# A graph layer and a mixture of experts over 10,000 nodes on one core: the first groups in another order

## The chip, the core and the metric

The kernel runs on one core of one Trainium2 chip. The metric is the device time of one execution in microseconds. Five engines each have an instruction queue of their own: TensorE (PE in the profile, its weight loads PEld), VectorE (DVE), ScalarE (ACT), GpSimd (POOL) and SyncE (SP), which here only issues DMAs. They meet at semaphores.

## The reference

`x` is 10,000 x 512 in float32; `src` and `dst` hold 2,500 edges, sorted by `dst`. What is computed, cut to what matters:

```python
z = layernorm(x)                                  # no scale, no shift
deg = edges that leave a node + 1; dis = 1/sqrt(deg)
h = z @ W.T + b
g = sum over edges (and a loop at each node) of dis[src] * dis[dst] * h[src], into dst
x = x + relu(g)
t = layernorm(x)
gate = softmax(t @ gate_w.T); the 4 largest of 16 are kept and normalised by a softmax
x = x + sum over the kept experts of gate_e * (gelu(t @ w1_e + b1_e) @ w2_e + b2_e)
      + the mean of two shared experts of the same form
```

All 16 experts are computed for every node, and the gate weighs their hidden rows (16 x 32 columns).

## The kernel before

Node rows lie 125 to a tile; four such tiles (J = 4) are a group of 500 nodes, and there are 20 groups (G). Every product is made of three matmuls of split operands (hi by hi, hi by lo, lo by hi), so "z_hi", "z_low", "xn_hi", "xn_low", "h_high" and "h_low" are copies and subtractions on ACT and DVE that make the parts.

The kernel has an edge stage, a start and a loop. The edge stage (to about 106 us) gathers the source rows of the edges, normalises them, sums those of one destination and writes the sums to a table in memory in four pieces (`write_sums`). For each group g the pipeline then is: `stats1` (row statistics, DVE), `ln1` (their reciprocal root, twelve tiny GpSimd operations), `scale1` (normalised rows into `z_tile`, ACT), an indirect DMA from GpSimd that fetches the table's rows for nodes with edges into `u_tile` (`fetch`; it skips the other rows, so `rows_for` clears the tile first), `add_edges` (DVE adds them to `z_tile`), a transpose, `gnn` (12 matmuls per tile), `residual1` (relu, residual and new statistics, DVE), `ln2` (GpSimd), `scale2` (into `xn_tile`, ACT), a transpose, `ffn1` (60 matmuls and the gate), `gate_probs` and `gate_combine` (DVE), `spread_comb` and `weigh` (gate weights times hidden rows), `ffn2` (56 matmuls), `residual2` and the store.

The order is written out by hand for each engine. `first()` holds the start: groups 0 and 1 up to `gnn`, then the transposes of z for group 2 and of xn for group 0, all by TensorE into two PSUM banks (`turn_z`, `turn_xn`). Then `body(g)` runs 18 times: on TensorE it does `ffn1(g)`, `gnn(g+2)` and `ffn2(g)`. From group 3 for z and group 1 for xn the transposes go another way: DVE turns 32 x 32 blocks into one shared tile, `blocks` (`z_turn`, `x_turn`), and 16 DMAs on SP's queue move the blocks to their places (`move_z`, `move_x`), after which ACT and DVE make the hi and lo parts (`z_high`, `z_rest`, `x_high`, `x_rest`). The tile is shared by both, so `x_turn(g+2)` waits for the moves of z(g+3) and `z_turn(g+3)` for those of x(g+1). In `body` DVE's order before is: `stats1(g+3)`, `gate_probs(g)`, `shared_low`, `gate_combine(g)`, `add_edges(g+3)`, `z_turn(g+3)`, `comb_low` (the gate's low part, which `spread_comb` waits for), then the residuals and `weigh`, `residual2(g,0)`, `x_rest(g+1)`, `residual2(g,1)`, `x_turn(g+2)`, two more `residual2`, `z_rest(g+3)`.

## Time and profile before

| | |
|---|---|
| median of three runs | 959.53 us (958.49 to 959.65) |
| the profiled execution | 958.81 us, of which span 957.1 us |
| busy share | PE 92%, DVE 80%, ACT 44%, POOL 40% |
| chain that ended last | PE 86%, POOL 5%, DVE 5%, issue 3% |
| mean granted clock of TensorE | 0.955 |

Busy time counts from an instruction's start to its end. A matmul's end is modelled, and matmuls overlap, so in a run of matmuls the distance from one start to the next tells what one costs. "Idle before <- X" names what ended an engine's wait. PEclk is the granted clock: 1.00 is 2.4 GHz and 0.50 is 1.2 GHz.

### The profile page before, as it was taken

To read this page: it belongs to the slowest core of one execution; us is meant where nothing else is said; L and a number is where in the kernel's file an instruction comes from. 1 tells how busy PE (TensorE), PEld (TensorE's weight loads), DVE (VectorE), ACT (ScalarE), POOL (GpSimd) and SP (SyncE) were. 2 spreads that over 40 slices of the span, in tenths; PEclk is the share of its full clock that TensorE was granted. 3 is DMA by queue.
4 is the path that set the end of the run, shared out by engine and by line. 5 is a ranking of instruction groups with operands and counts; after the bars stand their busy time and mean duration, and the time that the engine had idled before them with its cause. 6 is when DMAs were issued, how large, how long until landed. Compare 5 with 4: busy or idle time off the path is not lost.

```text
span 957.1 us, 12380 instructions
## 1 busy us (share of the span) xinstructions
PE 875.9 (92%) x3936; PEld 710.7 (74%) x3936; DVE 766.5 (80%) x1695; ACT 421.1 (44%) x716; POOL 387.1 (40%) x705
## 2 busy tenths in 40 slices
PE   5367467799999999999999999999999999999998
PEld 4246355688888887888888888888788887888876
DVE  6767847698897988979889798897988979876663
ACT  3273233545454454544545444454444454443431
POOL 8888757642342423434234242343432434110100
PEclk9597877799999999999999999999999999999999
DMA  6855270224353443534435335363353533321302
GB/s 165 186 143 149 68 170 12 45 62 129 74 150 73 127 130 74 151 75 119 132 75 154 93 96 136 70 159 90 96 139 73 152 91 95 98 65 57 87 10 76
DMA packets 74904, 99.22 MB, mean 104 GB/s; under 512 B 44083, under 2 KB 44083, under 8 KB 69840
## 3 DMA queue, kind: packets, MB, share of 16 engines
q1 hardware_dynamic: 49080, 89.01, 35.8%
q0 software_dynamic: 25760, 9.42, 4.8%
q8 instruction: 31, 0.51, 0.2%
q14 instruction: 33, 0.27, 0.1%
HBM read 55.06 MB, written 25.60 MB: 84 GB/s over the span
## 4 chain that ended last, share of the span: by engine, by line
PE 86%; POOL 5%; DVE 5%; issue 3%; DMA 1%; ACT 0%; POOLq 0%; DVEq 0%
PE ps L1471 28%; PE ps L1433 24%; PE ps L1509 23%; PE ps L1502 4%; POOL x_tile L444 2%; PE ps L1528 2%; PE ps L1364 1%; PE ps L1439 1%; PE ps L1517 1%; DVE z_tile L1039 1%; DVE same L867 1%; PE ps L1407 1%; DMA sums<-edge_sums,prior_row 0%; POOL u_tile L530 0%; PE ps L1336 0%
## 5 line engine op out<-in xcount | busy, mean ns | idle before, releaser
L505 POOL TENSOR_TENSOR sc<-st 125x4 f32<-125x4 f32 x40 | 11.0, 275 | 321.6 <-DVE st L1033 196.2
L1509 PE MATMUL ps<-w_lo,h_hi 128*125 128x512 f32 x320 | 126.1, 394 | 0.0
L1509 PE MATMUL ps<-w_hi,h_hi 128*125 128x512 f32 x320 | 126.0, 394 | 0.0
L1509 PE MATMUL ps<-w_hi,h_lo 128*125 128x512 f32 x320 | 125.9, 394 | 0.0
L530 POOL DMA_INDIRECT u_tile<-edge_sums,row_idx x80 | 107.7, 1346 | 35.7 <-issue 35.7
L1096 DVE TENSOR_TENSOR x_tile<-ps,x_tile 125x512 f32<-125x512 f32 x80 | 54.4, 683 | 77.5 <-PE ps L1509 75.3
L1471 PE MATMUL ps<-xT_hi,w_hi 128*128 128x500 f32 x380 | 107.0, 395 | 1.4 <-DVE xT_lo L1077 1.4
L674 ACT ACTIVATE xn_tile<-x_tile,sc 125x512 f32<-125x512 f32 x80 | 58.7, 805 | 101.6 <-POOL sc L556 95.4
L1471 PE MATMUL ps<-xT_hi,w_lo 128*128 128x500 f32 x380 | 102.5, 392 | 0.0
L1471 PE MATMUL ps<-xT_lo,w_hi 128*128 128x500 f32 x380 | 102.1, 390 | 0.0
L711 ACT ACTIVATE h_hi<-hid 128x500 fp32r<-128x500 f32 x80 | 48.5, 625 | 121.4 <-DVE hid L1101 117.6
L1433 PE MATMUL ps<-wg_hi,zT_lo 128*125 128x512 f32 x320 | 99.1, 405 | 0.0
L1433 PE MATMUL ps<-wg_hi,zT_hi 128*125 128x512 f32 x320 | 90.1, 404 | 0.0
L1433 PE MATMUL ps<-wg_lo,zT_hi 128*125 128x512 f32 x320 | 88.8, 399 | 0.0
L1471 PEld LDWEIGHTS ps<-xT_hi,w_lo 128*128 128x128 f32 x380 | 72.0, 189 | 15.3
L1471 PEld LDWEIGHTS ps<-xT_lo,w_hi 128*128 128x128 f32 x380 | 71.8, 189 | 14.9
L1471 PEld LDWEIGHTS ps<-xT_hi,w_hi 128*128 128x128 f32 x380 | 70.4, 190 | 15.3 <-DVE xT_lo L1077 1.8
L707 ACT ACTIVATE hid<-ps,b 128x500 f32<-128x500 f32 x80 | 54.0, 675 | 43.0 <-PE ps L1471 43.0
L1433 PEld LDWEIGHTS ps<-wg_hi,zT_hi 128*125 128x125 f32 x320 | 60.4, 190 | 15.5
L1433 PEld LDWEIGHTS ps<-wg_lo,zT_hi 128*125 128x125 f32 x320 | 59.9, 187 | 15.7
L1509 PEld LDWEIGHTS ps<-w_hi,h_hi 128*125 128x125 f32 x320 | 59.4, 186 | 14.9
L1509 PEld LDWEIGHTS ps<-w_lo,h_hi 128*125 128x125 f32 x320 | 59.2, 185 | 15.0
(213 smaller groups left out, 1782.8 us busy)
## 6 DMA issues: line engine op xcount, KB each, us to landing
xn_tile<-blocks SPq DMA_DIRECT2D x304, 64.0 KB, 2.0
x_tile<-in_x SPq DMA_DIRECT2D x20, 896.0 KB
z_tile<-blocks SPq DMA_DIRECT2D x272, 64.0 KB
out<-x_tile SPq DMA_DIRECT2D x19, 896.0 KB
edge_sums<-sums SPq DMA_DIRECT2D x4, 672.0 KB
x_tile<-in_x SPq DMA_DIRECT2D x20, 104.0 KB
out<-x_tile SPq DMA_DIRECT2D x19, 104.0 KB
edge_sums<-sums SPq DMA_DIRECT2D x4, 448.0 KB
```

The costliest lines, as they stand in the source:

```text
L444: gp.indirect_dma_start(edge_rows(b), None, x, bass.IndirectOffsetOnAxis(node_u[0:P, 0, b:b + 1], 0), bounds_check=N - 1, oob_is_err=False ...
L505: tt(t[0:P, 0, :], stats[0:P, :, 1], stats[0:P, :, 4], ALU.add).then_inc(done, 1)
L530: gp.indirect_dma_start(u_tile[0:P, j, :], None, table, bass.IndirectOffsetOnAxis(row_idx[0:P, j:j + 1], 0), bounds_check=table_end, oob_i ...
L674: sc.activation(xn_tile[0:P, j, :], x_tile[slot][0:P, j, :], ACT.Identity, bias=sc2[0:P, 11, j:j + 1], scale=sc2[0:P, 9, j:j + 1]).then_in ...
L707: sc.activation(hid[:, m, :], ps[:, ffn1_bank(g, m), 0:GN], ACT.Gelu, bias=b1[:, m:m + 1]).then_inc(act_done, 1)
L711: sc.activation(h_hi[:, m, :], hid[:, m, :], ACT.Copy).then_inc(h_hi_ok, 1)
L1096: v.tensor_tensor(x_j, ps[0:P, ffn2_bank(g, j), :], x_j, ALU.add).then_inc(out_ready, 1)
L1433: op = t.matmul(ps[0:P, GNN_BANK[j], :], lhs[:, j, c, 0:P], rhs[:, c, :], start=n == 0, stop=n == 3 * KC - 1)
L1471: op = t.matmul(ps[:, ffn1_bank(g, m), 0:GN], lhs[:, c, m, :], rhs[:, c].rearrange("p j q -> p (j q)"), start=n == 0, stop=n == 3 * KC - 1)
L1502: t.matmul(ps[0:P, ffn2_bank(g, j), :], lhs[:, MC, j * P:(j + 1) * P], rhs[:, MC, :], start=n == 0, stop=False)
L1509: op = t.matmul(ps[0:P, ffn2_bank(g, j), :], lhs[:, m, j * P:(j + 1) * P], rhs[:, m, :], start=False, stop=m == MC - 1 and n == 2)
L1528: t.matmul(ps[:, SPREAD[m % 2], 0:GN], expert_of[:, m, :], h_hi[:, MC, :], start=True, stop=True).then_inc(spread, 1)
```

## The change

It touches the start, `body(0)` and some GpSimd work of every group.

- TensorE: in the start, the four `turn_z(1, j)` and the four `turn_xn(j)` stand between the `gnn` blocks of groups 0 and 1. The four `turn_z(2, j)` move into `body(0)`, behind the first two routed `ffn1` blocks.
- GpSimd: the last quarter of `dis` and then `ln1(0)` come ahead of the clears; group 1 is fetched into an own buffer (`u_aside`, which is the `blocks` tile, free at that time); both buffers are cleared and `ln1(1)` is done ahead of `fetch(0)`; `fetch(1)` and `fetch(2)` follow at once. The index copy and the copy of `dis` are gone in all groups.
- DVE: the statistics of groups 0 and 1 come earlier, the four small `dis` products ahead of them; the residuals of group 0 stand between the parts of group 1; `z_low(2, j)` moves into `body(0)`, `x_turn(1)` behind `gate_combine(0)`, `add_edges(3)` and `z_turn(3)` behind `residual1(2, 3)`, and `x_turn(2)` behind the last `residual2(0)`.
- ACT: `scale2(1)` and `scale1(3)` trade places in `body(0)`.
- SP: the second layer's weights are loaded ahead of the last piece of the table; the small bias loads stay behind the first fetch.

The diff, without declarations and the hunk that only removes lines that another adds:

```diff
@@ -182,6 +181,11 @@
         z_cols, x_cols = by_column(z_tile), by_column(xn_tile)
+        u_aside = blocks[:, :, :, :, :].rearrange("p a c j r -> p (a c j r)").rearrange("p (j d) -> p j d", d=D)
+        def u_rows(g):
+            return u_aside if g == 1 else u_tile
@@ -361,24 +365,25 @@
                     load(s)
-                write_sums(NS - 1)
-                sp.wait_ge(u_in, 16 * J)
                 sp.wait_ge(main_free, 1)
...
                     sp.dma_start(w2_n[row:row + SF, MC, :], se_w2.rearrange("j f d -> (j f) d")).then_inc(w2_in, 16)
+                write_sums(NS - 1)
+                sp.wait_ge(u_in, 16 * J)
                 sp.wait_ge(b2_clear, 1)
...
                              se_b2.rearrange("(a j) d -> a (j d)", a=1).to_broadcast((CW, SH * D))).then_inc(b2_in, 16)
+                sp.wait_ge(u_aside_in, 16 * J)
                 sp.wait_ge(e_summed, K * NS)
...
                 load(NS)
-                move_x(1)
             def body(g):
+                if g == 0:
+                    move_x(1)
                 if 1 <= g and g + XS - 1 < G:
@@ -496,8 +501,8 @@
             dis_quarter(2)
+            dis_quarter(3)
             gather_prior(3)
-            dis_quarter(3)
@@ -516,25 +521,27 @@
-            def rows_for(g):
-                after(pool, z_ready, J * g)
-                gp.tensor_copy(row_idx[0:P, :], table_row[0:P, slice(g * J, (g + 1) * J)]).then_inc(idx_copied, 1)
-                gp.memset(u_tile[0:P, :, :], 0.0).then_inc(u_zeroed, 1)
-                pool.wait_ge(idx_copied, g + 1)
-                pool.wait_ge(u_zeroed, g + 1)
-                gp.tensor_tensor(sc1[0:P, 12, :], dis[0:P, slice(g * J, (g + 1) * J)], zero4[0:P, :], ALU.add).then_inc(ln1_done, 1)
+            def clear_rows(g):
+                gp.memset(u_rows(g)[0:P, :, :], 0.0).then_inc(u_cleared, 1)
             def fetch(g):
+                if g == 2:
+                    pool.wait_ge(z_ready, J)
+                elif g > 2:
+                    pool.wait_ge(z_ready, J * g)
+                if g >= 2:
+                    clear_rows(g)
+                pool.wait_ge(u_cleared, g + 1)
                 for j in range(J):
-                    gp.indirect_dma_start(u_tile[0:P, j, :], None, table,
-                                          bass.IndirectOffsetOnAxis(row_idx[0:P, j:j + 1], 0),
-                                          bounds_check=table_end, oob_is_err=False).then_inc(u_in, 16)
+                    gp.indirect_dma_start(u_rows(g)[0:P, j, :], None, table,
+                                          bass.IndirectOffsetOnAxis(table_row[0:P, g * J + j:g * J + j + 1], 0),
+                                          bounds_check=table_end, oob_is_err=False).then_inc(u_aside_in if g == 1 else u_in, 16)
...
                 cols = slice(g * J, (g + 1) * J)
-                at = LN1 * g + 1
+                at = LN1 * g
                 pool.wait_ge(st1_done, J * (g + 1))
+                after(pool, z_scaled, J * g)
                 half_rstd(st1, sc1, ln1_done, at)
@@ -556,29 +563,26 @@
             def first():
+                pool.wait_ge(s_ready, 4)
+                ln1(0)
                 pool.wait_ge(rows_ready, 2)
                 pool.wait_ge(main_free, 1)
-                rows_for(0)
-                pool.wait_ge(s_ready, 4)
-                ln1(0)
+                clear_rows(0)
+                clear_rows(1)
+                ln1(1)
                 pool.wait_ge(table_in, 64 * NS)
                 fetch(0)
-                rows_for(1)
-                ln1(1)
                 fetch(1)
+                fetch(2)
                 ln2(0)
-                rows_for(2)
                 ln1(2)
-                fetch(2)
                 ln2(1)
-                rows_for(3)
                 fetch(3)
...
                 if g + 4 < G:
-                    rows_for(g + 4)
                     fetch(g + 4)
@@ -716,22 +720,19 @@
                 scale1(0)
+                act.wait_ge(halved, 1)
+                sc.activation(w2_hi[:, :, :], w2_n[:, :, :], ACT.Copy).then_inc(w_hi, 1)
                 for j in range(J):
...
                 scale1(1)
-                act.wait_ge(halved, 1)
-                sc.activation(w2_hi[:, :, :], w2_n[:, :, :], ACT.Copy).then_inc(w_hi, 1)
+                act.wait_ge(b2_ready, 2)
+                sc.activation(b2_hi[0:SH0, :], b2_n[0:SH0, :], ACT.Copy).then_inc(b2_high, 1)
                 for j in range(J):
...
                 scale2(0)
-                act.wait_ge(b2_ready, 2)
-                sc.activation(b2_hi[0:SH0, :], b2_n[0:SH0, :], ACT.Copy).then_inc(b2_high, 1)
-                scale1(2)
-                for j in range(J):
-                    z_hi(2, j)
                 for j in range(J):
                     xn_hi(j)
-                scale2(1)
+                scale1(2)
@@ -761,10 +762,18 @@
                 gelu(g, 0)
+                if g == 0:
+                    z_hi(2, 0)
+                    z_hi(2, 1)
                 tanh(g, 0)
                 gelu(g, 1)
+                if g == 0:
+                    z_hi(2, 2)
+                    z_hi(2, 3)
                 tanh(g, 1)
-                if g + 3 < G:
+                if g == 0:
+                    scale2(1)
+                elif g + 3 < G:
                     scale1(g + 3)
@@ -773,6 +782,8 @@
                 h_high(g, 3)
+                if g == 0:
+                    scale1(3)
                 if g + 1 < G:
@@ -1013,15 +1014,28 @@
             v.tensor_tensor(s_node[0:P, :], kept[0:P, 0, :], dis2[0:P, :], ALU.add).then_inc(s_ready, 1)
+            dve.wait_ge(x_loaded[0], 32)
+            for j in range(J):
+                v.bn_stats(st1[0:P, j, :], x_tile[0][0:P, j, :]).then_inc(st1_done, 1)
+            dve.wait_ge(w_turned, 1)
+            dve.wait_ge(w1_in, 16 * 2 * KC)
+            v.tensor_copy(w1_n[:, :, MC, 0:E], ps[:, 5, GATE_COL:GATE_COL + KC * E].rearrange("p (c e) -> p c e", e=E)).then_inc(gate_in, 1)
+            wg_low(0)
+            wg_low(1)
+            edge_add(3)
+            dve.wait_ge(x_loaded[1], 32)
+            dve.wait_ge(ln1_done, LN1)
+            for j in range(J):
+                v.bn_stats(st1[0:P, j, :], x_tile[1][0:P, j, :]).then_inc(st1_done, 1)
             dve.wait_ge(w_hi, 3)
...
             dve.wait_ge(table_in, 64 * NS)
+            v.memset(b2_n[0:SH0, :], 0.0).then_inc(b2_clear, 1)
             v.memset(f32(h_hi[:, MC, :]), 0.0).then_inc(cleared, 1)
...
             v.memset(xn_tile[96:128, :, :], 0.0).then_inc(padded, 1)
-            v.memset(b2_n[0:SH0, :], 0.0).then_inc(b2_clear, 1)
             dve.wait_ge(cleared, 2)
@@ -1033,10 +1047,13 @@
             def add_edges(g):
-                dve.wait_ge(u_in, 64 * (g + 1))
+                if g == 1:
+                    dve.wait_ge(u_aside_in, 64)
+                else:
+                    dve.wait_ge(u_in, 64 * (g + 1 if g == 0 else g))
                 for j in range(J):
                     dve.wait_ge(z_scaled, J * g + j + 1)
-                    v.scalar_tensor_tensor(out=z_tile[0:P, j, :], in0=u_tile[0:P, j, :], scalar=sc1[0:P, 12, j:j + 1],
+                    v.scalar_tensor_tensor(out=z_tile[0:P, j, :], in0=u_rows(g)[0:P, j, :], scalar=dis[0:P, g * J + j:g * J + j + 1],
                                            in1=z_tile[0:P, j, :], op0=ALU.mult, op1=ALU.add).then_inc(z_ready, 1)
@@ -1056,6 +1073,8 @@
             def x_turn(g):
+                if g == 1:
+                    dve.wait_ge(z_ready, 2 * J)
                 after(dve, z_moved, 256 * (min(g + 1, G - 1) - 2))
@@ -1174,46 +1193,58 @@
             def first():
-                stats1(1)
+                dve.wait_ge(w2_in, 48)
+                v.tensor_scalar(w2_n[:, MC, :], w2_n[:, MC, :], 1.0 / SH, None, ALU.mult).then_inc(halved, 1)
                 add_edges(0)
...
                     z_low(0, j)
-                dve.wait_ge(w2_in, 48)
-                v.tensor_scalar(w2_n[:, MC, :], w2_n[:, MC, :], 1.0 / SH, None, ALU.mult).then_inc(halved, 1)
-                for j in range(J):
-                    residual1(0, j)
-                stats1(2)
-                add_edges(1)
-                for j in range(J):
-                    z_low(1, j)
-                dve.wait_ge(w_hi, KC + 2)
-                v.tensor_tensor(w2_lo[:, :, :], w2_n[:, :, :], f32(w2_hi[:, :, :]), ALU.subtract).then_inc(w_lo, 1)
                 dve.wait_ge(b2_in, 64)
...
                                            op0=ALU.mult, op1=ALU.add).then_inc(b2_ready, 1)
-                for j in range(J):
-                    residual1(1, j)
+                stats1(2)
+                residual1(0, 0)
+                add_edges(1)
+                residual1(0, 1)
+                z_low(1, 0)
+                residual1(0, 2)
+                z_low(1, 1)
+                residual1(0, 3)
+                z_low(1, 2)
+                dve.wait_ge(w_hi, KC + 2)
+                v.tensor_tensor(w2_lo[:, :, :], w2_n[:, :, :], f32(w2_hi[:, :, :]), ALU.subtract).then_inc(w_lo, 1)
+                z_low(1, 3)
                 dve.wait_ge(b2_high, 1)
...
                                        in1=b2_n[0:SH0, :], op0=ALU.mult, op1=ALU.add).then_inc(b2_placed, 1)
+                residual1(1, 0)
+                residual1(1, 1)
+                residual1(1, 2)
+                xn_low(0)
+                xn_low(1)
+                residual1(1, 3)
+                xn_low(2)
+                xn_low(3)
                 add_edges(2)
-                for j in range(J):
-                    z_low(2, j)
-                for j in range(J):
-                    xn_low(j)
-                x_turn(1)
...
                 gate_probs(g)
+                if g == 0:
+                    z_low(2, 0)
+                    z_low(2, 1)
                 shared_low(g)
+                if g == 0:
+                    z_low(2, 2)
+                    z_low(2, 3)
                 gate_combine(g)
-                if g + 3 < G:
+                if g == 0:
+                    x_turn(1)
+                elif g + 3 < G:
                     add_edges(g + 3)
@@ -1233,14 +1264,19 @@
                     residual1(g + 2, 3)
+                if g == 0:
+                    add_edges(3)
+                    z_turn(3)
                 residual2(g, 0)
...
                 residual2(g, 1)
-                if g + 2 < G:
+                if 0 < g < G - 2:
                     x_turn(g + 2)
...
                 residual2(g, 3)
+                if g == 0:
+                    x_turn(2)
                 if g + 3 < G:
@@ -1402,7 +1438,10 @@
                 pe.wait_ge(z_ready, J * g + j + 1)
-                after(pe, zT_lo_ok, J * g + j - 1)
+                if g == 2 and j < 2:
+                    pe.wait_ge(xT_lo_ok, j + 3)
+                else:
+                    after(pe, zT_lo_ok, J * g + j - 1)
                 for c in range(KC):
@@ -1413,7 +1452,7 @@
                 else:
-                    pe.wait_ge(zT_lo_ok, J * 2 + j + 3)
+                    pe.wait_ge(zT_lo_ok, J + j + 3)
                 for c in range(KC):
@@ -1531,21 +1570,37 @@
                 pe.wait_ge(cleared, 2)
-                for g in range(2):
-                    for j in range(J):
-                        turn_z(g, j)
-                    for j in range(J):
-                        gnn(g, j, 0)
-                        gnn(g, j, 1)
                 for j in range(J):
-                    turn_z(2, j)
-                for j in range(J):
-                    turn_xn(j)
+                    turn_z(0, j)
+                def whole(g, j):
+                    gnn(g, j, 0)
+                    gnn(g, j, 1)
+                whole(0, 0)
+                whole(0, 1)
+                turn_z(1, 0)
+                whole(0, 2)
+                turn_z(1, 1)
+                whole(0, 3)
+                turn_z(1, 2)
+                whole(1, 0)
+                turn_z(1, 3)
+                whole(1, 1)
+                whole(1, 2)
+                turn_xn(0)
+                turn_xn(1)
+                whole(1, 3)
+                turn_xn(2)
+                turn_xn(3)
...
                     ffn1(g, m)
+                    if g == 0 and m < 2:
+                        turn_z(2, 2 * m)
+                        turn_z(2, 2 * m + 1)
                 gnn(g + 2, 0, 0)
...
                 gnn(g + 2, 0, 1)

```

TensorE, from the first transposes of z (`z_tile`) on. Before:

```order
L1407 MATMUL ps<-ident,z_tile 128x125 x16
L1433 MATMUL ps<-wg_hi,zT_hi 125x512 x4
L1433 MATMUL ps<-wg_hi,zT_lo 125x512 x4
L1433 MATMUL ps<-wg_lo,zT_hi 125x512 x4
L1433 MATMUL ps<-wg_hi,zT_hi 125x512 x4
```

Now, from the second `gnn` block of group 0 on:

```order
L1472 MATMUL ps<-wg_hi,zT_hi 125x512 x4
L1472 MATMUL ps<-wg_hi,zT_lo 125x512 x4
L1472 MATMUL ps<-wg_lo,zT_hi 125x512 x4
L1446 MATMUL ps<-ident,z_tile 128x125 x4
L1472 MATMUL ps<-wg_hi,zT_hi 125x512 x4
L1472 MATMUL ps<-wg_hi,zT_lo 125x512 x4
L1472 MATMUL ps<-wg_lo,zT_hi 125x512 x4
L1446 MATMUL ps<-ident,z_tile 128x125 x4
```

Each transpose of a tile of group 1 has moved between two blocks of 12 matmuls.

GpSimd, ahead of the first fetch (`sc` are `ln1`'s scalars, `u_tile` and `blocks` the buffers). Before:

```order
L544 TENSOR_TENSOR sc<-s_node,sc 125x4
L530 DMA u_tile<-edge_sums,row_idx 125x512 x4
L522 COPY row_idx<-table_row 125x4
L523 MEMSET u_tile 125x2048
L526 TENSOR_TENSOR sc<-dis,zero 125x4
```

Now:

```order
L551 TENSOR_TENSOR sc<-s_node,sc 125x4
L536 DMA u_tile<-edge_sums,table_row 125x512 x4
L536 DMA blocks<-edge_sums,table_row 125x512 x4
L525 MEMSET u_tile 125x2048
L536 DMA u_tile<-edge_sums,table_row 125x512 x4
```

The scalars ahead of the fetch are now those of group 1, and three fetches follow each other.

DVE, end of `body(0)` and start of `body(1)`. Before (L1096 is `residual2`, L1051 on `xn_tile` is `x_turn(2)`):

```order
L1090 BN_STATS st<-x_tile 125x6
L1096 TENSOR_TENSOR x_tile<-ps,x_tile 125x512
L1073 TENSOR_TENSOR xT_lo<-xn_tile,xT_hi 128x3x4x32 x4
L1073 TENSOR_TENSOR xT_lo<-xn_tile,xT_hi 128x16x29
L1096 TENSOR_TENSOR x_tile<-ps,x_tile 125x512
L1051 STREAM_TRANSPOSE blocks<-xn_tile 128x4x4x32 x4
L1096 TENSOR_TENSOR x_tile<-ps,x_tile 125x512 x2
L1066 TENSOR_TENSOR zT_lo<-z_tile,zT_hi 128x4x4x32 x4
```

Now:

```order
L1109 BN_STATS st<-x_tile 125x6
L1056 SCALAR_TENSOR_TENSOR z_tile<-u_tile,dis,z_tile 125x512 x4
L1068 STREAM_TRANSPOSE blocks<-z_tile 128x4x4x32 x4
L1115 TENSOR_TENSOR x_tile<-ps,x_tile 125x512
L1092 TENSOR_TENSOR xT_lo<-xn_tile,xT_hi 128x3x4x32 x4
L1092 TENSOR_TENSOR xT_lo<-xn_tile,xT_hi 128x16x29
L1115 TENSOR_TENSOR x_tile<-ps,x_tile 125x512 x3
L1068 STREAM_TRANSPOSE blocks<-xn_tile 128x4x4x32 x4
```

`add_edges(3)` and `z_turn(3)` have come in from ahead of `comb_low`, and `x_turn(2)` stands behind all four `residual2(0)`.

## Rows read from the trace of the kernel before

**Rows 1.** Windows body(0), body(1): PE, PEld, DVE, ACT, POOL busy; clock; DMA.

```profile
179.34:221.17 41.83, 41.83 (x177) 33.90 (x178) 33.78 (x75) 21.83 (x36) 16.71 (x33) 0.95 0.29 65
221.17:260.82 39.65, 39.65 (x178) 32.13 (x177) 34.20 (x76) 18.52 (x32) 14.43 (x31) 1.00 0.44 111
```

**Rows 2.** Timeline of TensorE in the start: start, length, what, wait before.

```profile
126.76 1.90 PE L1407 MATMUL ps<-ident,z_tile 125*128 125x125 f32 x8 [19.95 <-DVE z_tile L1039]
...
130.89 1.86 PE L1433 MATMUL ps<-wg_hi,zT_hi 128*125 128x512 f32 x4
...
134.48 1.11 PE L1433 MATMUL ps<-wg_hi,zT_hi 128*125 128x512 f32 x4
...
137.32 1.11 PE L1433 MATMUL ps<-wg_hi,zT_hi 128*125 128x512 f32 x4
...
147.70 1.93 PE L1407 MATMUL ps<-ident,z_tile 125*128 125x125 f32 x8 [4.54 <-DVE z_tile L1039]
```

**Rows 3.** Timeline of GpSimd in the start.

```profile
106.15 1.80 POOL L523 MEMSET u_tile<- 125x2048 f32 x1
...
111.06 2.72 POOL L505 TENSOR_TENSOR sc<-st 125x4 f32<-125x4 f32 x1 [2.76 <-DVE s_node L1015]
...
117.36 1.34 POOL L530 DMA_INDIRECT u_tile<-edge_sums,row_idx  x1 [0.19 <-issue]
...
130.90 0.21 POOL L505 TENSOR_TENSOR sc<-st 125x4 f32<-125x4 f32 x1
```

**Rows 4.** Timeline of DVE in the start.

```profile
104.68 2.46 DVE L1006 BATCH_NORM_STATS2 st<-x_tile 125x6 f32<-125x512 f32 x4
107.06 3.06 DVE L936 TENSOR_TENSOR sums<-ps,sums 125x512 f32<-125x512 f32 x5
...
110.90 2.82 DVE L1017 TENSOR_TENSOR w_lo<-w_n,w_hi 128x2560 fp32r<-128x2560 f32 x1
...
125.86 2.74 DVE L1039 SCALAR_TENSOR_TENSOR z_tile<-u_tile,sc,z_tile 125x512 f32<-125x512 f32 x4 [4.66 <-DMA u_tile<-edge_sums,row_idx]
...
156.25 1.40 DVE L1195 SCALAR_TENSOR_TENSOR b_n<-sb_n,b_n 48x512 f32<-48x512 f32 x2
...
178.60 0.68 DVE L1077 TENSOR_TENSOR xT_lo<-ps,xT_hi 128x500 fp32r<-128x500 f32 x1 [0.15 <-ACT xT_hi L691]
```

**Rows 5.** TensorE alone by window: busy us (count), granted clock, DMA.

```profile
146.00:148.00 2.00, 0.30 (x2) 0.52 0.00 0
...
156.00:158.00 2.00, 2.00 (x10) 0.92 0.00 0
```

**Rows 6.** The chain that ended last: start us, us, what.

```profile
226.85 0.44 PE ps L1439 x4
...
239.88 0.46 PE ps L1528 x2
```

**Rows 7.** Timeline of DVE in body(0) and body(1).

```profile
199.03 0.67 DVE L1173 TENSOR_TENSOR h_hi<-ps,h_hi 16x500 fp32r<-16x500 f32 x1
...
209.37 0.69 DVE L1090 BATCH_NORM_STATS2 st<-x_tile 125x6 f32<-125x512 f32 x1
...
221.82 2.49 DVE L1066 TENSOR_TENSOR zT_lo<-z_tile,zT_hi 128x512 fp32r<-128x512 f32 x4
224.22 2.46 DVE L1033 BATCH_NORM_STATS2 st<-x_tile 125x6 f32<-125x512 f32 x4
227.40 0.23 DVE L1115 COPY lg<-ps 125x64 f32<-125x64 f32 x1 [0.71 <-PE ps L1439]
...
238.77 0.67 DVE L1173 TENSOR_TENSOR h_hi<-ps,h_hi 16x500 fp32r<-16x500 f32 x1
...
255.31 2.76 DVE L1051 STREAM_TRANSPOSE blocks<-xn_tile 128x512 f32<-128x512 f32 x4 [0.25 <-ACT xn_tile L674]
```

**Rows 8.** Timeline of SP's queue: the moves of z(3) in body(0).

```profile
199.02 10.34 SPq L341 DMA_DIRECT2D z_tile<-blocks  x16
```

**Rows 9.** The page's DMA issues; the last number is us from issue to landing.

```profile
xn_tile<-blocks SPq DMA_DIRECT2D x304, 64.0 KB, 2.0
```

18 lines of the change are left out of this document (4 added, 14 removed).

## Prediction

> **What bounds the kernel now.** I read the windows first. In body(0) and body(1) TensorE is busy all the time (41.83 of 41.83 us and 39.65 of 39.65 us), at clock 0.95 and 1.00 [rows 1]. From there on TensorE is the bound and only its own work, or a new wait in it, can move the end. The change adds no matmul and removes none. So the gain has to come from the time before body(0) starts: I look for the moment S at which `ffn1(0)` starts, 179.34 us before [rows 1]. TensorE's timeline tells why it is so late: it waits 19.95 us for the first `z_tile`, then does group 0, waits 4.54 us for group 1, and so on [rows 2]. Ahead of the first wait stands a chain over GpSimd: `ln1(0)` at 111.06, the fetch at 117.36, `add_edges(0)` at 125.86 [rows 3, 4].
>
> **Up to the first transposes: later by about 2.9 us.** DVE now does the small `dis` products and the statistics of group 0 as soon as it has cleared its tiles (about 103.4). The products took 0.94 us and the statistics 2.46 [rows 4], so `ln1(0)` starts near 106.9 and not at 111.06. It then ran in the open: 3.6 us, which is the 6.1 from 111.06 to the fetch less the 2.5 by which its first operation was long (2.72 against 0.21) [rows 3]. That ends at 110.5. Two clears of 1.80 follow [rows 3]: 114.15. Now comes what speaks against the change: `ln1(1)` stands ahead of `fetch(0)`. DVE meanwhile does its copy and two subtractions (1.5), the table's last sums (3.06), the statistics of group 1 (2.45) and right behind them, at 113.8, the split of w1 (2.82) [rows 4]. Before, that same instruction ran 110.90 to 113.72, and GpSimd's first scalar, started at 111.06, ended at 113.78 [rows 3, 4]: the small operation waited for the end of the large one. The first operation of `ln1(1)` starts at 114.2, in the same case, and ends at about 116.7; with the other 3.4 us the scalars are done at 120.1. So the fetch starts near 120.25, 2.9 later than before, although `ln1(0)` was 6.7 earlier. The table itself is no limit: its last sums come 1.25 later, some 116.2 for the whole. The Trainium skill ("SBUF — State Buffer", section "SBUF: two separate sides") says that a DVE instruction with two SBUF inputs and a GpSimd instruction that reads SBUF shut each other out for a whole instruction, whichever comes first. By that rule the clears, which read nothing, would pass and `ln1(1)` would not, which is the sum above; a sharing of bandwidth would instead cost it a fraction, and the fetch would start about 2.5 earlier.
>
> From the fetch's start to `add_edges(0)` it was 8.50 (117.36 to 125.86), from there to the first transposes 0.90, to the first `gnn` matmul 5.03 [rows 2 to 4]. So: adds at 128.75, first `gnn` at 133.8.
>
> **From there to S.** The first `gnn` block costs 3.59, a later one 2.84 (134.48 to 137.32) [rows 2], so two end at 140.2. Then `turn_z(1,0)` wants the first tile of `add_edges(1)`. DVE is done with `z_low(0)` at 135.5; in its order stand the two bias adds 1.4 [rows 4], the statistics 2.45 [rows 7], one residual with its statistics 1.4 and one add 0.7: 141.5. TensorE waits 1.4 us, where it waited 4.54 and more before [rows 2]. `fetch(1)` follows `fetch(0)` with nothing between and has landed at about 135.2, so it is off the path. Then six blocks of 2.84 (17.0) and six groups of four transposes at about 0.5 (the same four cost 0.44 in the chain at full clock [rows 6]): 161.9 for the end of `gnn(1,3)` and its neighbours. The scalars of `ln2(0)` lie beside this: last residual of group 0 at 150.1, 3.6 us, and again 2.8 of being shut out by the split of w2, then `scale2(0)`: first xn tile at 157.6, wanted at 158.1. It just fits. The tail is DVE's: residual 1.4, two `xn_low` of 0.68 [rows 4], with `turn_xn(2)` and `(3)` beside: S = 165.1 against 179.34. **Gain 14.2.** Bounds: without the wait in the middle 163.7; with one more spell at half clock 170. The latter from this: after the wait before 147.70 the clock fell to 0.52 and came back ten us later [rows 2, 5], and ten us at half speed lose five.
>
> **body(0): +1.8.** It takes in the four `turn_z(2, j)`, 16 transposes, at 0.44 for four [rows 6]. Their waits: `z_low(2, 0)` comes right behind `gate_probs(0)`, at S+11.1, and TensorE wants it at S+11.6. The gate is combined at S+18.8, `turn_comb` comes at S+19.3; `x_turn(1)` (2.76) takes the place of `add_edges(3)` and `z_turn(3)` ahead of `comb_low`, which ends at S+22.3 for S+22.5. So no stall, and body(0) takes 41.83 + 1.8 = 43.6. It holds 2 us of half clock as before (0.95 of 41.83 [rows 1]); if TensorE comes warm out of the denser start, up to 2 go.
>
> **body(1): +7.5, a new wait.** This is the price. `add_edges(3)` and `z_turn(3)` now stand behind `residual1(2,3)`. Before, `comb_low` began at 199.03, that is S+19.7, and the last of those residuals ended at 210.06: 11.0 us with no gap for DVE [rows 7]. Now `comb_low` begins at S+21.6, so the residuals end at S+32.65, the adds at S+35.3, `z_turn(3)` at S+37.8. Before it was over when the moves began, 199.02, S+19.7 [rows 8]. The 16 moves take 10.34 to issue [rows 8] and 2.0 to land [rows 9]: S+50.1. `x_turn(2)` waits for them, since it writes the shared `blocks` tile; so does `z_high(3)` on ACT, and behind that in ACT's queue `logits(1)`, which TensorE wants at its sixth us of body(1). Behind `x_turn(2)` on DVE stand `z_rest(3)` (2.49), `stats1(4)` (2.46) and `gate_probs(1)` [rows 7]: 50.1 + 2.75 + 2.45 + 2.45 = S+57.75. Body(1) starts at S+43.6, so `gate_probs(1)` starts 14.1 into it; before it was 227.40 - 221.17 = 6.2 [rows 1, 7]. That is 7.9 late. The slack at the end of that path was the gap from the end of `comb_low` (238.77 + 0.67) to `spread_comb` at 239.88 [rows 6, 7], 0.44. **So body(1) costs 7.5 more.** Part of it shows as a wait at `turn_logits` (4 to 5 us) and the rest ahead of `spread_comb`. Beside it GpSimd has `ln2(2)` behind `fetch(4)`, whose wait for `add_edges(3)` also moved; `scale2(2)` then ends at about S+51.2, within 1 us of the other limit, so I add nothing. Later groups: `x_turn(3)` came 27.9 after `gate_probs(1)` before (255.31 - 227.40 [rows 7]), its moves are there by then, so the wait does not repeat; nor is it won back, since TensorE has no idle time there. Bounds of this term: 0, if `x_turn(2)` finds the tile free, to 10, if the clock falls in the stalls and the rest of body(1) does not hide it.
>
> **Nothing.** The two copies that go in each group lie on GpSimd, busy 14.43 of 39.65 [rows 1]. The w2 load moved ahead of the last table pieces has landed (5 to 6 us from 103.5) before those begin at 110.2; if it had not, `fetch(0)` would be late by the rest, at most 2. The bias loads go out at the first landing (128.7) and are needed at 135.5.
>
> **Sum.** -14.2 + 1.8 + 7.5 = -4.9. The profiled execution took 958.81 with 1.7 outside the span, so 953.9 by it; the median of three was 0.7 higher, and I forecast 959.5 - 4.9 = 954.6.
>
> **Rivals.**
> - *The wait in body(1) isn't met* (`x_turn(2)` or the gate are not on the path, by slack that I counted too small). Then -12.4: 947.1. For it: DVE is idle 5.5 of 39.65 us in body(1) [rows 1]. Against: that slack lies behind `x_turn`, not between it and the gate.
> - *The scalars aren't shut out*: `ln1(1)` slips through beside the w1 split, the fetch starts 2.5 earlier, 952.1. Against: rows 3 and 4 show the opposite.
> - *Slower: the clock.* TensorE's work in the start is now cut by small waits. If it stays at 1.2 GHz from the wait at 140.2 to S, each of six `gnn` blocks costs 2.3 more (12 matmuls at 0.43, which the first four from 130.89 took, for 0.237 = 2.84/12) and the six groups of transposes 0.5 each: up to 17 us. From three blocks on (6.9) the gain of 4.9 is gone and it is slower: 961.5; with all six near 971. For it: clock 0.52 after the wait before 147.70 [rows 5]. Against: a wait of 1.4 is short beside that of 4.54. The Trainium skill ("TensorE: Matmul & The Clock Gate", section "HAM oscillation — how this bites in real kernels") warns that matmul work cut up by waits is throttled again and again; by that rule this rival is the likely one if other waits than the one at 140.2 appear.
>
> **Chances.** Forecast 0.60 (own range 951.5 to 958), no wait 0.15, scalars free 0.10, clock 0.12, a change that shows nothing 0.03. The range for 8 in 10 is 947 to 960. A measurement here tells 0.2%, about 1.9 us, from no change: faster 0.84, same 0.05, slower 0.11.
>
> **What would show it.** First scalar of `ln1(1)` about 2.5 us long and the fetch near 120.2; first transposes near 129.7; one wait of 1 to 2 us in the start; `ffn1(0)` near 165; body(0) 43 to 44 us without idle time; in body(1) a wait of TensorE of 4 to 5 us at the logits and a second one before `spread_comb`, and an `x_turn(2)` that begins as the moves of z(3) land, some 50 us after S. From body(2) on 39.65 us a group. Wrong would be: S later than 170, a body(1) of 40 us, or a wait that comes again in body(2).

## The result, and the profile after

| | before | after |
|---|---|---|
| median of four runs, us | 959.03 (958.49 to 959.65) | 947.33 (947.28 to 948.05) |
| span of the profiled execution | 957.1 | 945.6 |
| mean granted clock of TensorE in it | 0.955 | 0.973 |

The ratio is 0.9879, with a 95% interval of 0.9862 to 0.9897. The change gives 11.7 us (between the two medians) where 4.9 were forecast. The sign was right, and so were the mechanisms of the fetch and of the new wait in `body(1)`. The size was not: 947.33 lies at the edge of the range of 947 to 960 and outside the likeliest case's own, 951.5 to 958. The forecast of 954.6 started from the median of three, 959.53; with a fourth run it is 959.03, which explains 0.5 of the miss. The mean clock says little here: the other three executions of the changed kernel showed 0.962, 0.971 and 0.962 at nearly the same time.

The windows of the kernel after, with the borders at S, the start of `body(1)`, of `body(2)` and of `body(3)`, answer to [rows 1]. Columns: length, then busy us and count of PE, PEld, DVE, ACT and POOL, then clock and DMA.

```profile
126.00:140.00 14.00, 9.60 (x38) 7.95 (x39) 9.76 (x16) 5.70 (x9) 11.55 (x10) 0.64 0.44 112
140.00:163.68 23.68, 21.31 (x108) 16.75 (x106) 20.59 (x30) 8.46 (x14) 11.10 (x31) 1.00 0.29 56
163.68:205.07 41.39, 41.39 (x192) 33.84 (x193) 35.50 (x79) 20.99 (x36) 20.45 (x32) 1.00 0.21 48
205.07:251.61 46.54, 41.72 (x178) 33.35 (x177) 36.49 (x80) 23.25 (x40) 16.91 (x40) 0.96 0.49 111
251.61:291.15 39.54, 39.54 (x177) 32.12 (x177) 34.11 (x76) 18.51 (x32) 14.52 (x29) 1.00 0.43 111
```

The first row is the cold start, at 0.64. From 140 on the clock is 1.00, through the rest of the start and all of `body(0)`. The third row has no idle time; the fourth has 4.82 us of it and is 7.0 longer than the fifth. Against before, the span divides so:

| stretch | before | after | difference | forecast |
|---|---|---|---|---|
| to S | 179.34 | 163.68 | -15.66 | -14.2 |
| `body(0)` | 41.83 | 41.39 | -0.44 | +1.8 |
| `body(1)` | 39.65 | 46.54 | +6.89 | +7.5 |
| the rest | 696.28 | 693.99 | -2.29 | 0 |
| sum | 957.1 | 945.6 | -11.5 | -4.9 |

All four misses lie on the same side: 1.5, 2.2, 0.6 and 2.3.

GpSimd's and DVE's timelines of the start, of the kernel after; they answer to [rows 3, 4]. Columns: start, length, engine, what, and in brackets the wait ahead.

```profile
112.19 1.81 POOL L525 MEMSET blocks<- 125x2048 f32 x1
113.96 2.27 POOL L510 TENSOR_TENSOR sc<-st 125x4 f32<-125x4 f32 x1
116.18 0.20 POOL L511 TENSOR_TENSOR sc<-st 125x4 f32<-125x4 f32 x1
...
119.40 0.20 POOL L551 TENSOR_TENSOR sc<-s_node,sc 125x4 f32<-125x4 f32 x1
120.23 1.34 POOL L536 DMA_INDIRECT u_tile<-edge_sums,table_row  x1 [0.62 <-issue]
```

```profile
113.36 2.81 DVE L1031 TENSOR_TENSOR w_lo<-w_n,w_hi 128x2560 fp32r<-128x2560 f32 x1
...
128.83 2.74 DVE L1056 SCALAR_TENSOR_TENSOR z_tile<-u_tile,dis,z_tile 125x512 f32<-125x512 f32 x4 [7.04 <-DMA u_tile<-edge_sums,table_row]
...
140.47 2.72 DVE L1056 SCALAR_TENSOR_TENSOR z_tile<-blocks,dis,z_tile 125x512 f32<-125x512 f32 x4
```

The first scalar of `ln1(1)` takes 2.27 us, and the next, of the same size, 0.20. It ends (116.23) as the split of w1 on DVE ends (116.17). The fetch starts at 120.23 and the adds at 128.83, where 120.25 and 128.75 were forecast. The clear beside it (from 112.19, 1.81) is no longer than the 1.80 of [rows 3], although DVE's split runs beside its last 0.6 us; nor is the split (2.81 against 2.82).

TensorE's timeline of the kernel after, start, answers to [rows 2]:

```profile
129.72 1.90 PE L1446 MATMUL ps<-ident,z_tile 125*128 125x125 f32 x8 [20.94 <-DVE z_tile L1056]
...
133.86 2.05 PE L1472 MATMUL ps<-wg_hi,zT_hi 128*125 128x512 f32 x4
...
137.77 1.08 PE L1472 MATMUL ps<-wg_hi,zT_hi 128*125 128x512 f32 x4
...
141.26 0.65 PE L1446 MATMUL ps<-ident,z_tile 125*128 125x125 f32 x4 [0.56 <-DVE z_tile L1056]
...
160.85 1.02 PE L1457 MATMUL ps<-ident,xn_tile 125*128 125x125 f32 x8
163.68 0.49 PE L1510 MATMUL ps<-xT_hi,w_hi 128*128 128x500 f32 x1 [1.82 <-DVE xT_lo L1096]
```

One wait of 4.54 has become one of 0.56, and behind it TensorE works through to the last transposes at full clock.

The second place is `body(1)`. SP's queue, ACT and DVE of the kernel after, answering to [rows 7, 8]:

```profile
198.87 10.95 SPq L345 DMA_DIRECT2D z_tile<-blocks  x16
```

```profile
208.38 2.93 ACT L678 ACTIVATE xn_tile<-x_tile,sc 125x512 f32<-125x512 f32 x4 [11.82 <-POOL sc L563]
211.29 2.19 ACT L690 ACTIVATE zT_hi<-z_tile 128x512 fp32r<-128x512 f32 x4
213.38 0.56 ACT L740 ACTIVATE logits_f<-ps 128x500 f32<-128x500 f32 x1
```

```profile
211.29 2.49 DVE L1068 STREAM_TRANSPOSE blocks<-xn_tile 128x512 f32<-128x512 f32 x4 [5.32 <-DMA z_tile<-blocks]
213.70 2.45 DVE L1085 TENSOR_TENSOR zT_lo<-z_tile,zT_hi 128x512 fp32r<-128x512 f32 x4
216.08 2.46 DVE L1047 BATCH_NORM_STATS2 st<-x_tile 125x6 f32<-125x512 f32 x4
218.46 0.20 DVE L1134 COPY lg<-ps 125x64 f32<-125x64 f32 x1
...
229.78 0.67 DVE L1192 TENSOR_TENSOR h_hi<-ps,h_hi 16x500 fp32r<-16x500 f32 x1
```

`x_turn(2)` (the first DVE row) waits 5.32 us for the moves of z(3), and begins at 211.29. On ACT the logits stand behind `z_high(3)`, which begins at 211.29 as well: there `scale2(2)` ends at the same moment, so two limits coincide, as the prediction had them within 1 us. TensorE's timeline there:

```profile
209.60 1.06 PE L1510 MATMUL ps<-xT_lo,w_hi 128*128 128x500 f32 x4
214.05 0.46 PE L1510 MATMUL ps<-xT_hi,w_hi 128*128 128x500 f32 x1 [3.38 <-issue]
214.35 0.73 PE L1478 MATMUL ps<-ident,logits_f 128*125 128x128 f32 x4
214.73 1.60 PE L1510 MATMUL ps<-xT_hi,w_hi 128*128 128x500 f32 x3
216.13 1.87 PE L1510 MATMUL ps<-xT_hi,w_lo 128*128 128x500 f32 x4
...
230.50 0.73 PE L1567 MATMUL ps<-h_hi,expert_of 128*128 128x500 f32 x2 [1.43 <-DVE h_hi L1192]
```

The wait of 3.38 ends as ACT's `logits` ends (213.94). The profile names no releaser and calls it issue, but the kernel's order has TensorE wait for `logits(1)` just ahead of this matmul. Then the four matmuls that took 1.06 take 1.87: TensorE runs at half clock. The wait of 1.43 is for `comb_low`.

### The profile page after: what moved, and what is told of

It reads as the page before. It is cut to its first block, busy times and chain, and to the rows that moved or that the text cites. A ratio compares the mean times of both kernels' runs of the same rounds, so it can differ in the third digit from the quotient of the medians.

```text
span 945.6 us, 12343 instructions
## 1 busy us (share of the span) xinstructions
PE 873.7 (92%) x3936; PEld 712.0 (75%) x3936; DVE 763.6 (81%) x1695; ACT 419.6 (44%) x716; POOL 381.3 (40%) x665
## 4 chain that ended last, share of the span: by engine, by line
PE 80%; DVE 8%; POOL 5%; issue 3%; DMA 2%; SPq 1%; ACT 0%; POOLq 0%; DVEq 0%
PE ps L1510 27%; PE ps L1548 22%; PE ps L1472 22%; PE ps L1541 4%; PE ps L1567 2%; POOL x_tile L449 1%; SPq L345 1%; PE ps L1400 1%; DMA x_tile<-in_x,node_u 1%; PE ps L1478 1%; PE ps L1556 1%; DVE z_tile L1056 1%; DVE blocks L1068 1%; PE ps L1446 1%; DVE same L878 1%
## 5 line engine op out<-in xcount | busy, mean ns | idle before, releaser
L536 POOL DMA_INDIRECT u_tile<-edge_sums,table_row x76 | 98.6, 1298 | 28.0 <-issue 21.8
L525 POOL MEMSET u_tile<- 125x2048 f32 x19 | 34.4, 1810 | 98.8 <-DVE z_tile L1056 98.8
L1548 PEld LDWEIGHTS ps<-w_hi,h_lo 128*125 128x125 f32 x320 | 59.3, 185 | 15.0
```

Of the source, the lines that this page charges most:

```text
L525: gp.memset(u_rows(g)[0:P, :, :], 0.0).then_inc(u_cleared, 1)
L536: gp.indirect_dma_start(u_rows(g)[0:P, j, :], None, table, bass.IndirectOffsetOnAxis(table_row[0:P, g * J + j:g * J + j + 1], 0), bounds_c ...
L1548: op = t.matmul(ps[0:P, ffn2_bank(g, j), :], lhs[:, m, j * P:(j + 1) * P], rhs[:, m, :], start=False, stop=m == MC - 1 and n == 2)
```

## The experiments

The ratios are to the kernel before, timed beside each; the four kernels on the copies are single executions. "S" is the start of `ffn1(0)`. "The change" stands for the kernel after.

### The price of `ln1(1)` ahead of the fetch

```diff
                 clear_rows(1)
-                ln1(1)
                 pool.wait_ge(table_in, 64 * NS)
                 fetch(0)
+                ln1(1)
                 fetch(1)
```

> The changed kernel with one edit: on GpSimd ln1(1) stands behind fetch(0) and no longer ahead of it. Theory (port): in the changed kernel ln1(1) ran from 113.96 to 119.60, 2.1 us of it shut out by DVE's split of w1, and fetch(0) had to wait for it. So fetch(0) should start when the table has landed, near 116, 4 us earlier; add_edges(0) near 124.7, ffn1(0) near 159.7, and the time near 943.3. Rival: the table is what fetch(0) waits for (its last write is issued until 112.8 and lands up to 120): then the fetch stays at 120.2 and the time at 947.3. Second rival: ln1(1), now later, makes scale1(1) late: ffn1(0) gains less than 2 us.

Measured: 944.27 (943.75 to 944.65), ratio 0.985 (0.9833 to 0.9866), 3.1 less than the change. S is 160.24, 3.4 earlier. GpSimd in this kernel:

```profile
116.87 1.34 POOL L536 DMA_INDIRECT u_tile<-edge_sums,table_row  x1 [2.67 <-DMA edge_sums<-sums]
...
123.06 0.21 POOL L510 TENSOR_TENSOR sc<-st 125x4 f32<-125x4 f32 x1
```

The fetch starts 3.4 earlier and now waits for the table, and the scalar that took 2.27 takes 0.21 with no two-input DVE work beside it. So the scalars that the change put ahead of the fetch cost it 3.4 us net. The first of them was 2.07 too long (2.27 - 0.20); this kernel takes the whole chain of scalars out of the way, so it doesn't measure that part by itself.

### The order of DVE and ACT in `body(0)`

```diff
@@ body on DVE
+                if g == 0:
+                    x_turn(1)
                 gate_probs(g)
...
                 gate_combine(g)
-                if g == 0:
-                    x_turn(1)
-                elif g + 3 < G:
+                if g + 3 < G:
                     add_edges(g + 3)
+                if 0 < g and g + 3 < G:
                     z_turn(g + 3)
                 comb_low(g)
+                if g == 0:
+                    z_turn(3)
...
-                if g == 0:
-                    add_edges(3)
-                    z_turn(3)
                 residual2(g, 0)
...
-                if 0 < g < G - 2:
+                if g < G - 2:
                     x_turn(g + 2)
                 residual2(g, 3)
-                if g == 0:
-                    x_turn(2)
```

On ACT `scale2(1)` comes right behind `logits(0)`, and `scale1(3)` at its usual place.

> The changed kernel with the order of body(0) mended: scale2(1) right behind the copy of the logits, x_turn(1) ahead of gate_probs(0), add_edges(3) back behind gate_combine(0), z_turn(3) right behind comb_low(0), x_turn(2) back between the second and third residual2(0), scale1(3) back ahead of the third gelu. Theory (shared blocks tile): body(1) took 46.54 us instead of 39.6 because x_turn(2) began only when the moves of z(3) had landed; z_turn(3) now ends 10 us earlier, so TensorE's waits of 3.4 and 1.4 us in body(1) go and the half clock behind them: 6.9 us less, the time near 940.5, at most 1 us of it lost again by z_turn(3) ahead of the gate weights. Rival: the lateness came from GpSimd, ln2(2) behind fetch(4), or from ACT: then body(1) stays above 44 us.

Measured: 943.51 (943.26 to 944.76), ratio 0.984 (0.9823 to 0.9856), 3.8 less than the change; 940.5 was expected. The windows, with borders at S = 163.46, inside `body(0)`, at `body(1)` and at `body(2)`:

```profile
163.46:168.00 4.54, 4.54 (x14) 3.65 (x15) 4.54 (x8) 1.91 (x4) 4.07 (x8) 0.65 0.00 0
168.00:209.37 41.37, 39.29 (x180) 31.20 (x179) 34.37 (x76) 24.16 (x41) 20.51 (x34) 1.00 0.28 64
209.37:249.00 39.63, 39.63 (x178) 32.21 (x177) 34.12 (x76) 18.50 (x32) 14.56 (x29) 1.00 0.45 113
```

`body(1)` has no idle time and takes 39.6: its 6.9 were this order and nothing else. But `body(0)` takes 45.91 for 41.39. Of the 4.5, 2.1 are waits, the largest this one of TensorE, in `turn_z(2, 2)`:

```profile
176.35 1.20 PE L1442 MATMUL ps<-ident,z_tile 125*128 125x125 f32 x8 [1.61 <-DVE zT_lo L1059]
```

and 1.6 are the clock of 0.65 in the first window: the first four blocks of matmuls take 5.29, and 3.74 in the change. The start ahead of it is the same in both kernels. The remaining 0.9 is not assigned. The wait comes with the mend itself: `turn_z(2, 2)` waits for `z_low(2, 0)`, that for `z_hi(2, 0)` on ACT, and there `scale2(1)` (2.93 us) now stands ahead of it, so that it begins 11.5 after S instead of 7.4. The half clock may belong to this one execution: it is the slowest of its four (944.76; the others took 943.26 to 943.70). The mend moves both limits of `x_turn(2)`, so it does not tell the moves from `scale2(2)`.

### The order of TensorE in the start

```diff
-                whole(0, 0)
-                whole(0, 1)
-                turn_z(1, 0)
...
-                turn_xn(2)
-                turn_xn(3)
+                for j in range(J):
+                    whole(0, j)
+                for j in range(J):
+                    turn_z(1, j)
+                for j in range(J):
+                    whole(1, j)
+                for j in range(J):
+                    turn_xn(j)
```

> The changed kernel with TensorE's start in the old order: all of gnn(0), the four turn_z(1), all of gnn(1), the four turn_xn(0); turn_z(2) stays in body(0), the other engines as in the changed kernel. Theory A (the interleaving carries the gain): ffn1(0) starts near 173 or later, time above 955. Theory B (the second buffer and the early orders on DVE and GpSimd carry it, the interleaving hides only the ping-pong of transposes with ACT and DVE, about 2 us at turn_z(1) and 3 us at turn_xn): ffn1(0) near 168.5, body(0) at most 2 us longer by half clock; time near 952 to 954.

Measured: 953.01 (950.73 to 954.45), ratio 0.9932 (0.9913 to 0.9951), 5.7 more than the change; its profiled span, 952.7, is 7.1 more. Windows, with a border at S = 168.75:

```profile
140.00:168.75 28.75, 23.56 (x110) 18.51 (x108) 20.49 (x30) 8.59 (x14) 10.99 (x31) 0.92 0.23 42
168.75:178.00 9.25, 9.25 (x33) 7.62 (x34) 4.97 (x8) 5.42 (x9) 7.85 (x11) 0.69 0.03 7
```

S is 5.1 later. TensorE is idle 5.19 us between 140 and S, where the change has 2.37 in its window. Then `body(0)` begins at clock 0.69: its `gate_probs` starts 9.90 after S instead of 7.27 (170.95 - 163.68), 2.6 more. Before the change it was 8.35 (187.69 - 179.34), without the eight transposes that now stand ahead of it, and 6.23 in `body(1)` at full clock: a spell of 2.1. So the interleaving is worth 5.1 at S. With the old order all seven profiled executions (the kernel before twice, four variants of it below, and this kernel) begin `body(0)` with such a spell, of 1.5 to 2.8 us, and with the dense order six of seven do not.

### A buffer of its own for the second fetch

```diff
-            return u_aside if g == 1 else u_tile
+            return u_tile
...
             def fetch(g):
-                if g == 2:
-                    pool.wait_ge(z_ready, J)
-                elif g > 2:
+                if g >= 1:
                     pool.wait_ge(z_ready, J * g)
-                if g >= 2:
                     clear_rows(g)
...
-                clear_rows(1)
                 ln1(1)
```

> The changed kernel with group 1 fetched into u_tile again: GpSimd waits for add_edges(0), clears, and fetches. From the trace of the changed kernel: add_edges(0) ends at 131.5, the clear at 133.3, four fetches of 1.58 and the landing bring add_edges(1) to 142.1 where it began at 140.5. Theory: the second buffer is worth 1.6 us, ffn1(0) starts near 165.3, time near 949. Rival (the buffer carries the gain, as its 20 us between the two adds before suggest): ffn1(0) at 168 or later, time above 952.

Measured: 951.18 (950.54 to 952.04), ratio 0.9922 (0.9906 to 0.9939), 3.9 more than the change, between the two expectations; S is 167.89, 4.2 later. TensorE in this kernel:

```profile
143.30 1.09 PE L1439 MATMUL ps<-ident,z_tile 125*128 125x125 f32 x4 [2.70 <-DVE z_tile L1049]
144.05 2.05 PE L1465 MATMUL ps<-wg_hi,zT_hi 128*125 128x512 f32 x4
145.90 1.38 PE L1465 MATMUL ps<-wg_hi,zT_lo 128*125 128x512 f32 x4
...
161.06 1.35 PE L1450 MATMUL ps<-ident,xn_tile 125*128 125x125 f32 x8 [0.49 <-ACT xn_tile L674]
```

The second group arrives 2.0 later (142.49 against 140.47), and that makes the wait 2.70 instead of 0.56. Behind the longer wait the next matmuls run at half clock (2.05 for what takes 1.18 in the change): from the first transposes of group 1 to the second it is 4.74 instead of 3.27, 1.5 more. The rest, 0.7, comes with a wait for the first xn tile.

### Addresses in SBUF

The change frees two small tiles, so many tiles lie elsewhere. Three kernels looked for the 2.3 us of "the rest" there: the change with two pads (meant to restore the old addresses modulo 128), the change with `prior_row` back at its place and two smaller pads (meant to have exactly the old addresses), and the kernel before with its tensors moved (meant to have exactly the new ones).

```diff
@@ the kernel before, moved
+        row_idx, dis_now, pad = sb("row_idx", [128, J], U32), sb("dis_now", [128, J]), sb("pad", [128, 12])
...
-        row_idx = sb("row_idx", [128, J], U32)
-        st1, sc1 = sb("st1", [128, J, 6]), sb("sc1", [128, LN1, J])
+        st1, sc1 = sb("st1", [128, J, 6]), sb("sc1", [128, 12, J])
@@ the change, prior_row back
-        prior_row = sb("prior_row", [128, NB], U32)
...
+        prior_row = sb("prior_row", [128, NB], U32, early)
...
+        pad1 = sb("pad1", [128, J])
         st1, sc1 = sb("st1", [128, J, 6]), sb("sc1", [128, LN1, J])
+        pad2 = sb("pad2", [128, J])
```

> The changed kernel with two unused tensors (48 and 32 bytes a partition) that put every later tensor back to the same address modulo 128 as in the kernel before. Its groups from body(2) on took 39.53 us each, before 39.66: 2.3 us over 17 groups. Theory (addresses): the period returns to 39.66 and the time rises by 2.3 to 949.6. Rival (the two GpSimd instructions and waits that are gone in each group): it stays at 39.53 and 947.3.

> The changed kernel with every tensor at exactly the address that it had before (prior_row back among the early tensors, with waits for the last gather ahead of the w2 load and of the second clear, which cost nothing where they stand). Addresses: a group takes 39.66 and the time is near 949.6. Instructions: 39.53 and 947.3.

> The kernel before, every instruction of it, with the tensors at the addresses of the changed kernel (row_idx and the copy of dis moved up, 48 unused bytes behind them). A group took 39.66 us before and 39.53 in the changed kernel; with the addresses put back modulo 128 it took 39.59. Theory (addresses): 39.53 here, and the time 2.3 lower than before, about 956.5. Rival (the two GpSimd instructions a group that are gone): 39.66 and no change. If both have a share, in between.

Measured, in that order: 947.67 (947.04 to 948.13), ratio 0.9886 (0.9869 to 0.9902); 946.84 (946.54 to 948.23), ratio 0.988 (0.9864 to 0.9897); 957.46 (956.02 to 958.48), ratio 0.9984 (0.9975 to 0.9994). None of the three has the addresses that its expectation names. As the kernels build, every tensor takes a multiple of 32 bytes a partition, and `sc2`, whose length hangs on `LN1`, is 32 bytes shorter where `LN1` is 12. The pads were counted without the first and leave out the second. Against the kernel before, in bytes a partition:

| kernel | weights (`wg_lo` to `w2_hi`) | tiles from `lg` on (`u_tile`, `z_tile`, `zT_hi`, `h_hi` and others) |
|---|---|---|
| the change | +96 | 0 |
| the change, two pads | +160 | +96 |
| the change, `prior_row` back | 0 | -32 |
| before, moved | +128 | +64 |

So these runs say what moving tensors does, and not what the old or new addresses do. The change keeps its gain at all three of its placements. The kernel before gains 0.16% by being moved, under what counts here as a difference, though its groups are steadily shorter (below).

### The two GpSimd copies of each group

The kernel before once more, then with both copies taken out, with the index copy alone taken out, and with the index copy out and the copy of `dis` made but not read:

```diff
@@ both out
-                gp.tensor_copy(row_idx[0:P, :], table_row[0:P, slice(g * J, (g + 1) * J)]).then_inc(idx_copied, 1)
                 gp.memset(u_tile[0:P, :, :], 0.0).then_inc(u_zeroed, 1)
...
-                gp.tensor_tensor(sc1[0:P, 12, :], dis[0:P, slice(g * J, (g + 1) * J)], zero4[0:P, :], ALU.add).then_inc(ln1_done, 1)
...
@@ both out, and in the last of the four
-                    v.scalar_tensor_tensor(out=z_tile[0:P, j, :], in0=u_tile[0:P, j, :], scalar=sc1[0:P, 12, j:j + 1],
+                    v.scalar_tensor_tensor(out=z_tile[0:P, j, :], in0=u_tile[0:P, j, :], scalar=dis[0:P, g * J + j:g * J + j + 1],
```

> The kernel before, unchanged, for a second profile. If the length of a group is a property of the program, it is 39.66 again (starts of gate_probs from body(1) on); if it wanders from run to run, it may be anything from 39.5 to 39.7, and the 0.13 between the two kernels means nothing.

> The kernel before without the two small GpSimd copies a group (the index copy and the copy of dis), every tensor at its old address. The changed kernel at the old addresses took 39.50 a group. Theory (the copies): 39.50 here, some 2.7 us off the time. Rival (something else of the change, or the place of the code): 39.6 or more.

> The kernel before without the index copy alone; the fetch takes its indices from table_row. If the copies matter by what they do beside the matmuls, it lies between the run without both and the kernel before; if the index tile next to the small tensors matters, all of the gain is here.

> The kernel before, without the index copy (as in the run before it, 39.66 to 39.67 us a group), with the copy of dis still made by GpSimd, but add_edges reads its scalar from the whole dis tile and not from the copy. The same result. It differs from the run with both copies gone (39.51 to 39.53 a group, its gnn stretch 12.46 us against 12.62) by the GpSimd operation alone. Theory A, the GpSimd operation itself costs the 0.13 us: 39.66 a group again, the gnn stretch 12.6, about 958 to 959 us in all. Theory B, where the add reads its scalar (and with it how DVE's work falls) costs it: 39.52 a group, gnn stretch 12.46, about 955.5 us.

The kernel with both copies out does not have every tensor at its old address, as its expectation says: its `LN1` is 12, and all tiles from `lg` on lie 32 bytes lower. The other two lie exactly as the kernel before.

One execution each: 958.2, 955.31 and 959.14 beside 958.67 for the kernel before, and 958.51 beside 958.5. The distance from one `gate_probs` to the next, and TensorE's stretch from the first `gnn` matmul to the first of `ffn2` in one group in the middle, are steadier than such a single time. The distance is the mean of the 15 from `body(2)` on; "us in all" is the median where a kernel ran more than once:

| kernel | us a group | `gnn` stretch | us in all | weights, tiles moved by |
|---|---|---|---|---|
| before (also the repeat) | 39.67 | 12.61 | 959.03 | 0, 0 |
| before, no index copy | 39.67 | 12.62 | 959.14 | 0, 0 |
| before, no index copy, `dis` copied but not read | 39.67 | 12.62 | 958.51 | 0, 0 |
| before, no copies | 39.53 | 12.46 | 955.31 | 0, -32 |
| before, moved | 39.57 | 12.51 | 957.46 | +128, +64 |
| the change, `prior_row` back | 39.50 | 12.43 | 946.84 | 0, -32 |
| the change, two pads | 39.59 | 12.53 | 947.67 | +160, +96 |
| the change | 39.53 | 12.53 | 947.33 | +96, 0 |

TensorE in the group around 440 us with both copies out, and below it with the copy of `dis` made and not read; first and last block of `gnn`, and `ffn2`:

```profile
431.69 1.09 PE L1431 MATMUL ps<-wg_hi,zT_hi 128*125 128x512 f32 x4
...
443.21 1.09 PE L1431 MATMUL ps<-wg_lo,zT_hi 128*125 128x512 f32 x4
444.15 0.39 PE L1500 MATMUL ps<-w_lo,h_hi 128*125 128x512 f32 x1
```

```profile
433.18 1.09 PE L1431 MATMUL ps<-wg_hi,zT_hi 128*125 128x512 f32 x4
...
444.85 1.11 PE L1431 MATMUL ps<-wg_lo,zT_hi 128*125 128x512 f32 x4
445.80 0.40 PE L1500 MATMUL ps<-w_lo,h_hi 128*125 128x512 f32 x1
```

12.46 us against 12.62, without a wait in either: most blocks of the 48 `gnn` matmuls are a little longer (a block of four takes 1.11 and not 1.09). The index copy does nothing, and whether DVE reads the copy of `dis` does nothing: both were tried with every tensor at its place. The copy of `dis` itself was never taken out alone, since the same edit moved the tiles by 32 bytes. And moving tensors is enough: the kernel before with all its instructions and its tensors moved takes 39.57, so 0.10 of the 0.14 needs no copy gone, and the change with nothing but two unused tensors added takes 39.59 for 39.53. Whether the copy of `dis` has a share is not shown, nor how the placement acts. In the change itself 0.08 of the 0.14 lies in the `gnn` stretch.

### Both mended orders together

The edits of the first two experiments in one kernel.

> The changed kernel with the edits of the first two experiments together: fetch(0) ahead of ln1(1), and body(0) in the mended order. They act at different places, so they should add: 3.0 us from the first, 3.8 from the second, time near 940.5, faster than both kernels. If body(0) is at full clock all through, up to 1.6 less; if the earlier fetch only moves a wait, no less than 943.5.

Measured: 940.9 (939.64 to 942.34), ratio 0.9815 (0.9798 to 0.9831). It beats the kernel before by 1.85% and the change by 6.4 us; the two edits alone gave 3.1 and 3.8, so they nearly add up. S is 159.82, and `body(0)` begins at full clock. What is left in it is a wait of 2.08 in `turn_z(2, 2)` for `z_low(2, 0)`, again behind `scale2(1)` on ACT, and a spell of half clock behind that (1.84 and 1.87 for what takes 1.16 and 1.06 in the change); the other wait in the first row lies in the start:

```profile
PE ps L1442 <- DVE zT_lo L1059: 2.8, 2, 2.1
```

(Engine, what waits, releaser: us in all, times, longest.)

```profile
171.62 1.20 PE L1442 MATMUL ps<-ident,z_tile 125*128 125x125 f32 x8 [2.08 <-DVE zT_lo L1059]
172.58 1.84 PE L1506 MATMUL ps<-xT_hi,w_hi 128*128 128x500 f32 x4
174.21 1.87 PE L1506 MATMUL ps<-xT_hi,w_lo 128*128 128x500 f32 x4
```

## Why the prediction was right in kind and wrong in size

Four terms of the sum failed, and all in one direction. "Nothing" stood for the rest of the program, which became 2.3 us shorter; `body(0)` was given 2 us of half clock that did not come (2.2); the tail ahead of S was written too long (1.5); and the new wait cost 0.6 less than forecast.

**Up to the first transposes: later by 2.9.** Right as a whole, by two small misses that cancel: the scalars were done at 119.60 and not at 120.1, and the gap ahead of the fetch was 0.62, where 0.15 was written. The fetch was 2.87 later than before (120.23 against 117.36), and the expected shutting out is there and can be taken away. By the Trainium skill ("SBUF — State Buffer", section "SBUF: two separate sides") a GpSimd instruction that reads SBUF waits out a DVE instruction with two SBUF inputs; the trace agrees, 2.27 us for an operation of 0.20. The clear, which reads nothing, neither waited nor held up the split that began beside it.

**From there to S: -14.2.** Mis-sized by 1.5. The middle went as worked out: the first tile of group 1 at 141.26 (141.5), the last transposes over at about 161.9 (161.9), `turn_xn(0)` without a wait at 157.03 (158.1). The failing term is the tail behind it, written as 3.2 (a residual, then two `xn_low`). The residual lay mostly beside the transposes (161.05 to 162.46), and little more than the last pair of `xn_low` was left: TensorE waited 1.82. Part of the miss is in the adding up: 141.5 + 17.0 + 6 x 0.5 is 161.5, and 1.4 + 2 x 0.68 is 2.8, so the terms named give S = 164.3 and not 165.1.

**body(0): +1.8.** The 16 transposes cost 1.86 (41.39 against 39.53 of a full-clock group), and no stall came, as forecast. The failing term is the 2 us of half clock that the step kept "as before". The last 14.34 us ahead of S tell the cases apart, in the kernel before and then after:

```profile
165.00:179.34 14.34, 7.45 (x35) 5.21 (x34) 9.97 (x16) 5.50 (x10) 10.39 (x18) 0.67 0.04 8
```

```profile
149.34:163.68 14.34, 12.53 (x64) 9.89 (x62) 12.32 (x18) 6.68 (x11) 9.95 (x30) 1.00 0.01 2
```

Before, TensorE was busy for 7.45 of them and entered `body(0)` cold; after, it was busy for 12.53, and the clock was 1.00 throughout `body(0)`. The step named this ("up to 2 go") and chose the other end. The kernel with TensorE's old order has the spell again, 2.6 us of it, with everything else of the change: so it is the denser order that took it away. The order does not guarantee it: with the same start the profiled execution of the kernel with the other `body(0)` had a spell of 1.6, and the kernel with both mends, the same `body(0)` behind as dense a start, did not. Nor is the spell a fixed length: two executions of the kernel before differ by 0.5 in it (`gate_probs(0)` 8.35 and 7.83 after S).

**body(1): +7.5, a new wait.** Right in place, cause and size: +6.9. `x_turn(2)` began 6.2 into `body(1)` (forecast 6.5), as the moves landed; `gate_probs(1)` 13.4 into it (14.1); it did not come again in `body(2)`. How the 6.9 divide was not foreseen: idle 3.38 and 1.43, and some 2 of half clock behind the first wait. The second experiment shows that the price is all of the order of `body(0)`: there `body(1)` takes 39.6.

**Nothing: the two copies.** Wrong, 2.3 us. The argument was that GpSimd is idle two thirds of a group, so that work taken from it is free. What it left out is that the change also moves tensors. A group takes 0.14 less, with no wait gone; over the 15 distances from `body(2)` to `body(17)` that is 2.1 of the 2.3. Of the 0.14, 0.10 came in the kernel before by moving its tensors alone. The index copy has no share. Whether the copy of `dis` has one stays open, because the kernel without it has its tiles elsewhere too.

**The rivals.** The time of "the wait in body(1) isn't met", 947.1, is the measured one, and its mechanism is refuted: the wait was met at nearly full price, and other gains covered it. "The scalars aren't shut out" is refuted by the 2.27. The clock rival went the other way. Its reason, that TensorE's work in the start is cut by small waits, did not hold, as between the first `gnn` matmul and the last transposes there was one wait, of 0.56. The Trainium skill ("TensorE: Matmul & The Clock Gate", section "HAM oscillation — how this bites in real kernels") expects work cut by waits to be throttled again and again. The traces agree where waits were longer: after 2.08 us with both mends, after 2.70 with one buffer, and after 3.38 in `body(1)`, the next matmuls ran at 1.2 GHz. After 0.56, and after 1.61 in the second experiment, they did not, and after the 1.82 ahead of S they did in one execution of seven.

## What to carry to other kernels

A stretch that runs partly at half clock should not be carried over as a constant when the change makes the work ahead of it denser: it is a term with two ends, here 2.2 us apart. An order changed for the start is paid for in the first steady groups, in the shared buffer that now comes free later, and it is worked out by following that buffer to the next reader, as was done here; it can then be mended, which gave another 3.8 us. Work ahead of a gate on the path is worth moving behind it even if it is small, since beside a large two-input DVE instruction a small GpSimd operation can last until that one ends (2.27 us for 0.20). An edit that frees or shortens a tile moves every tile behind it, here worth up to 0.10 us a group; a kernel built to tell an instruction from a placement is to be compared by its addresses before its time is read.

## What the runs showed of the hardware that was not expected

- Where the tensors lie changed the pace of matmuls with every instruction kept and no wait in the stretch: the `gnn` stretch of the kernel before took 12.51 us instead of 12.61, and a group 39.57 instead of 39.67, with most of its tensors moved by 64 to 128 bytes a partition (the mechanism stays open).
- The same start gave a `body(0)` at full clock in one execution (1.00) and one at 0.65 for its first 4.5 us in another, behind the same last wait of 1.8 us.
- DVE's two-input split, begun while a GpSimd clear ran, kept its 2.81 us and the clear its 1.81, while a GpSimd operation that reads, begun 0.6 us into the split, took 2.27 for 0.20.
